# RWKV layer on one core: the reload of x issued behind the sixteen transfers of v instead of ahead of them

**Profiler page.** How to read it: one execution, slowest core, us unless ns; L and a number is a source line. 1 busy time by engine, 2 the same in 40 slices (tenths; PEclk the granted TensorE clock), 3 DMA queues, 4 the chain that set the end, 5 groups by cost and what they waited for, 6 DMA issues and landing times.

```text
span 855.1 us, 20141 instructions
## 1 busy us (share of the span) xinstructions
PE 747.3 (87%) x8616; PEld 522.7 (61%) x8616; DVE 506.6 (59%) x782; ACT 320.3 (37%) x602; POOL 359.4 (42%) x208
## 2 busy tenths in 40 slices
PE   4597779998799988998799987999799987999777
PEld 3475466846666565746667566756667565745743
DVE  2443873587637963488536973479546873466541
ACT  1021283317432472316532383315632273415311
POOL 1004634573255532673455632674444732573000
PEclk9688899999999998999899998999899998999979
DMA  6701000200011000201001000100002000100000
GB/s 194 325 1 26 1 9 2 50 21 14 3 33 18 25 8 2 51 2 32 2 20 31 25 8 2 45 8 31 3 1 50 26 8 2 23 3 26 3 0 25
DMA packets 29442, 24.81 MB, mean 29 GB/s; under 512 B 22128, under 2 KB 23984, under 8 KB 28336
## 3 DMA queue, kind: packets, MB, share of 16 engines
q1 hardware_dynamic: 29360, 23.54, 9.5%
HBM read 14.09 MB, written 4.19 MB: 21 GB/s over the span
## 4 chain that ended last, share of the span: by engine, by line
PE 70%; DVE 10%; issue 9%; ACT 5%; POOL 4%; DMA 2%; SPq 0%; DVEq 0%; POOLq 0%; ACTq 0%
PE FB L487 21%; PE BAB L699 7%; PE FB L495 7%; PE FA L738 6%; PE FA L717 6%; PE FB L524 4%; PE BAB L677 3%; PE FA L547 3%; DVE half L1144 3%; PE BAB L613 3%; PE BAB L657 2%; POOL pp L421 2%; DMA thR<-thB 2%; DVE half L1160 2%; PE BAB L479 2%
## 5 line engine op out<-in xcount | busy, mean ns | idle before, releaser
L390 POOL TENSOR_TENSOR xmix<-xmix,sx 128x1024 f32<-128x1024 f32 x28 | 67.6, 2414 | 185.7 <-ACT xmix L839 185.7
L421 POOL TENSOR_TENSOR pp<-rT,kT 128x2048 f32<-128x2048 f32 (+1 forms) x32 | 108.6, 3404 | 43.8 <-DVE rT L1079 24.4
L487 PE MATMUL FB<-xmix,wk_s 128*128 128x256 f32 x256 | 72.6, 447 | 3.3 <-issue 3.3
L437 POOL TENSOR_TENSOR acc<-acc,half 128x512 f32<-128x512 f32 x32 | 45.3, 1416 | 55.7 <-DVE half L1160 53.5
L411 POOL TENSOR_TENSOR pp<-half,kT 128x1024 f32<-128x1024 f32 x8 | 21.3, 2665 | 111.4 <-ACT rT L827 111.4
L392 POOL TENSOR_TENSOR xmix<-xmix,xnT 128x1024 f32<-128x1024 f32 x28 | 66.4, 2373 | 2.2
L487 PEld LDWEIGHTS FB<-xmix,wk_s 128*128 128x128 f32 x256 | 57.3, 229 | 14.6 <-issue 4.5
L1160 DVE TENSOR_REDUCE half<-half 128x256 f32<-128x2048 f32 (+2 forms) x32 | 64.5, 2016 | 0.6
L487 PE MATMUL FB<-xmix,wg_s 128*128 128x256 f32 x256 | 64.3, 401 | 0.0
L487 PEld LDWEIGHTS FB<-xmix,wg_s 128*128 128x128 f32 x256 | 48.6, 197 | 22.5 <-issue 16.4
L717 PE MATMUL FA<-vexp,fk_s 128*128 128x256 f32 x256 | 59.6, 393 | 2.7 <-DVE vexp L1290 2.7
(11 more groups left out here) (124 smaller groups left out, 1342.2 us busy)
## 6 DMA issues: line engine op xcount, KB each, us to landing
xt<-x SPq DMA_DIRECT2D x8, 512.0 KB, 3.7
vp<-vT SPq DMA_DIRECT2D x128, 32.0 KB, 1.9
out<-vexp SPq DMA_DIRECT2D x8, 512.0 KB, 2.8
wk_s<-wk SPq DMA_DIRECT2D x1, 1024.0 KB, 6.8
wv_s<-wv SPq DMA_DIRECT2D x1, 1024.0 KB, 8.8
wr_s<-wr SPq DMA_DIRECT2D x1, 1024.0 KB, 10.9
wg_s<-wg SPq DMA_DIRECT2D x1, 1024.0 KB, 12.9
wo_s<-wo SPq DMA_DIRECT2D x1, 1024.0 KB, 14.9
```

The costliest lines, as they stand in the source:

```text
L390: nc.gpsimd.tensor_tensor(slot, slot, sx[:], ALU.mult).then_inc(s_["mixm_ready"], 1)
L421: ins = nc.gpsimd.tensor_tensor(pp[:, i % 2, 0:size].rearrange("p (n i j) -> p n i j", i=m, j=m), spread(r.unsqueeze(3), 3, m), spread(k.u ...
L437: nc.gpsimd.tensor_tensor(a, a, added(i).rearrange("p (n m) -> p n m", m=m), ALU.add).then_inc(s_["acc_ready"], 1)
L487: ins = nc.tensor.matmul(dst[:, c * L:(c + 1) * L], weight[:, q, c * P:(c + 1) * P], src[:, q, :], start=(q == 0), stop=(q == C - 1))
```

**Starting point.**

- time, median of three runs: 854.35 us (854.35 to 857.14)
- the profiled execution: 857.14 us, span 855.1 us
- PE busy: 747.3 us (87%)
- DVE busy: 506.6 us (59%)
- POOL busy: 359.4 us (42%)
- ACT busy: 320.3 us (37%)
- chain that ended last: PE 70%, DVE 10%, issue 9%, ACT 5%, POOL 4%, DMA 2%
- SyncE's time to issue the sixteen vp transfers, in the six repeats with a reload: 10.33, 10.35, 11.53, 10.35, 11.87, 10.32 us
- that issue begins at: 155.48, 251.79, 350.76, 446.95, 545.50, 641.33 us
- mean granted TensorE clock: 0.941 of full speed

**Reference program.**

```python
xn = _ln(x, ln1_w, ln1_b)                     # x is (8, 256, 512)
sx = _token_shift(xn, state[:, i1])
x5 = xn[:, :, None] + sx[:, :, None] * (maa_stack + xxx)
w = exp(-exp(time_decay + tanh(x5[:, :, 1] @ decay_w1) @ decay_w2))
r, k, v = x5[:, :, 3] @ Wr.T, x5[:, :, 0] @ Wk.T, x5[:, :, 2] @ Wv.T
def step(s, rkvw):                            # scanned over the 256 tokens
    a = k_t[:, :, :, None] * v_t[:, :, None, :]
    out = einsum('bhk,bhkd->bhd', r_t, u * a + s)
    return (a + w_t[:, :, :, None] * s, out)
x = x + att * g @ Wo.T                        # att: outs, group-normed; this x is x1
...
x = x + rr * (kk @ ffn_Wv.T)
```

**Change tried.** In `sync`, in every place where a reload of x stands ahead of a `prime` (the sixteen vp transfers), the two change places. `prime(b)` waits for v of row b, `reload(b, par)` for both halves of x1 of row b-2. The waits themselves, the transfers and the other engines stay as they are.

```diff
             turn(1)
+            prime(1)
             reload(2, 0)
-            prime(1)
             store(0)
             with sp.Fori(0, PAIRS - 1) as j:
                 turn(2 * j + 2)
+                prime(2 * j + 2)
                 reload(2 * j + 3, 1)
-                prime(2 * j + 2)
                 store(2 * j + 1)
                 turn(2 * j + 3)
+                prime(2 * j + 3)
                 reload(2 * j + 4, 0)
-                prime(2 * j + 3)
                 store(2 * j + 2)
             turn(B - 2)
+            prime(B - 2)
             reload(B - 1, 1)
-            prime(B - 2)
             store(B - 3)
```

**Effect.** Run time went up by 0.61%.

The changed kernel takes 859.14 us (median of 11 runs, 858.03 to 862.81) against 854.45 us for the kernel before, run beside it (median of 11, 852.72 to 857.25). The ratio is 1.0061, with a 95% interval of 1.0042 to 1.0081: slower by some 5 us, which is 0.6%. The ratios in this document are estimated from all the runs and are not the quotients of the two medians.

The account below looks back on a forecast made before the run. TensorE and VectorE hand each other the chain of waits; SyncE's queue matters only when data land later than VectorE asks. Losses of 2 x 0.9 + 4 x 0.4 = 3.4 us gave 857.5 us, range 853.8 to 863.5.

Parts of the forecast that it names:

- The early transfers buy nothing: SyncE's queue: vp transfers start about 2.4 us earlier, without gain, since vp's first use at 366.29 waited for TensorE.
- When x lands: SyncE's reload: issued at about 359.9 instead of 350.33, lands 3.7 us later near 363.6; statistics of x begin 4.4 us late.
- The feared landing 1.5 us slower: Reload behind sixteen small-piece transfers lands some 1.5 us later than 3.7; six repeats lose 9 us more, 866 us.
- The slack takes up most of it: VectorE: 2.40 us idle leaves the first decay step 2.1 us late; 1.19 us idle before the multiply takes up more.
- What is left at the end: VectorE passes 0.9 us to the chain in two repeats with long issues, an estimated 0.4 us in the other four.
- The likeliest case, within 0.5%: Whole kernel: time stays within 0.5% of the kernel before; chance 0.57.

**Why the prediction was right, and which term it left out.**

**The outcome and its cause.** The change made the kernel slower, from 854.45 to 859.14 us (ratio 1.0061, interval 1.0042 to 1.0081), because the reload of x is issued behind sixteen transfers and lands after VectorE is free for it. VectorE waited 21.8 us for x in the six repeats with a reload, where it had not waited for it before. Slack took up most of that. What each repeat lost is read from the stretch between VectorE's second addition of x1 (L1271) and the next L524 matmul on TensorE: 1.07 us on average, 6.4 in sum. With the sixteen transfers started as early as in the changed kernel, but the reload issued behind the fourth of them, the kernel took 856.07 us against 854.67 (ratio 1.0007, interval 0.9992 to 1.0022). With the transfers held back until x1 was ready, and so the reload 2 us later still, it took 868.78 us. In these kernels the time follows the landing of x and not the start of the sixteen transfers.

**The early transfers buy nothing: right.** v's copy released them 2.4 us earlier relative to x1, as forecast. Their first use had been waiting for TensorE and not for them, and the kernel with early transfers and an early reload was no faster.

**When x lands: right.** The forecast, for the repeats with the longest issues, was a reload issued 11.5 us after v is ready, 3.7 us to land, and statistics of x that begin 4.4 us later. In the third repeat they began 13.98 us after the second x1 addition instead of 9.76, 4.2 us later. The feared landing 1.5 us slower, which would have made 866 us, did not come: the median from issue to landing was 3.7 us in the changed kernel as before.

**The slack takes up most of it: right in kind.** With the reload behind the twelfth transfer VectorE waited 1.20 us for x in the fourth repeat and the stretch stayed at 45.16 us. There the idle 2.2 us before the first decay step, which waits for GpSimd's product, paid for it. In the third repeat of that kernel a wait of 3.02 us was covered too: the first multiply with vp still waited 0.69 us for TensorE.

**What is left at the end: a term was left out.** The prediction let 0.9 us through in the two repeats with long issues and 0.4 us in the other four, 3.4 us in sum. The traces have 1.16 and 1.13 us in the two, and 1.16, 1.27, 1.00 and 0.71 in the four. Since the two long ones differ by up to 0.44 us between kernels without any late x, the four show the miss best. The step that failed was to follow VectorE alone, and to pass on only what was left behind the idle time before the multiply, as if nothing behind it could grow. That part by itself came to less than forecast: the multiply began 0.15 to 0.66 us late, 2.6 us in sum. The rest came through GpSimd. VectorE's first decay step also releases GpSimd's second product, of 2.36 us. That product started 15.6 to 15.8 us after the x1 addition before and 16.7 to 17.7 us after it in the changed kernel. Before, it was over, or within 0.1 us of it, when VectorE came to the norm of x. In the changed kernel it still ran, and the norm pair took 1.52 to 2.25 us instead of 0.99, which adds 4.4 us in sum. Here are the product and the pair in the third repeat, of the kernel before and then of the kernel after:

```profile
365.18 2.35 POOL L421 TENSOR_TENSOR pp<-rT,kT 128x1024 f32<-128x1024 f32 x1 [0.77 <-DVE rT L1079]
368.03 0.99 DVE L1002 TENSOR_SCALAR kvs<-xt,mv,rs 128x512 f32<-128x512 f32 x2
```

```profile
370.72 2.36 POOL L421 TENSOR_TENSOR pp<-rT,kT 128x1024 f32<-128x1024 f32 x1
372.30 1.53 DVE L1002 TENSOR_SCALAR kvs<-xt,mv,rs 128x512 f32<-128x512 f32 x2
```

In the fourth repeat the multiply was 0.57 us late and the stretched pair added 0.54, so the second decay step was 1.10 us late and the stretch 1.00 us longer. The first two repeats had the longest pairs, 1.97 and 2.25 us. There the late x held up GpSimd as well: the addition of eps and the reciprocal root for the new x stand ahead of the product in GpSimd's order, and the product began 0.53 and 0.79 us after the first decay step had ended, instead of 0.1. With the norm moved beside a 3.8 us product in the same changed kernel, the pair took 3.61 to 3.63 us and ended just after the product, so the overlap is what stretches it. That the kernel would lose only the 2.6 us without the overlap is worked out and not run.

In the Trainium skill, the page "SBUF — State Buffer", section "Who interferes with whom", has GpSimd share a pair of SBUF ports with VectorE, and lets a `tensor_scalar` in a two-port mode be blocked for the whole of a GpSimd instruction. By that rule, the trace agrees: the norm is a `tensor_scalar`, the product had begun before it, and its pair ends 0.74 us after the product, whether 1.5 or 3.6 us after its own start. That this `tensor_scalar` runs in such a mode no run here shows.

**Range and chances.** The prediction's sum is 3.4 us where the ratio gives 5.2 (0.0061 of 854.45); its 857.5 us stands 3.15 us above the 854.35 of the kernel before. The measured 859.14 us lies in the range of 853.8 to 863.5. The likeliest case, within 0.5%, was missed by a little: 1.0061 lies just beyond it, and the interval from 1.0042 reaches into it. The missing size is the GpSimd term. That the total still fell into the range is owed to the width of the range and not to that term.

**What to carry to other kernels.**

In a queue of transfers that one engine issues in order, put first what is needed first, and count the issue time of what stands ahead: here sixteen transfers held the queue for 10.3 to 11.5 us, though they landed 1.9 us (median) after their issue. Slack found as idle time before one instruction covers only that instruction's own chain; follow each semaphore that the late work releases to the other engines, and look for pairs of instructions on VectorE and GpSimd that come to overlap when one of them moves.

**What the runs showed of the hardware.**

A GpSimd `tensor_tensor` on SBUF held back a VectorE `tensor_scalar` until it ended: 0.99 us for a pair became 3.61 to 3.63 us beside a product of 3.83 to 3.84 us, and 1.52 to 2.25 us beside one of 2.36 us. In all these repeats the product had begun first, and the pair ended 0.73 to 0.75 us after it.

It may also go the other way. GpSimd's tiny addition of eps (L362, two elements a partition) took 0.19 us in the kernel before; in the second repeat of the kernel after it took 1.83 us, where it came to lie beside VectorE's three multiplies of the first decay step. First GpSimd's timeline of the kernel after, then VectorE's:

```profile
266.87 1.83 POOL L362 TENSOR_TENSOR ve<-mv,eps_s 128x2 f32<-128x2 f32 x1 [1.28 <-DVE mv L997]
```

```profile
266.71 0.74 DVE L1084 TENSOR_TENSOR ktok<-wT 128x512 f32<-128x512 f32 x1
267.35 0.70 DVE L1074 TENSOR_TENSOR kT<-kT,wT 128x512 f32<-128x512 f32 x1
267.95 0.70 DVE L1079 TENSOR_TENSOR rT<-rT,wT 128x512 f32<-128x512 f32 x1
```

It ends at 268.70, just after the third multiply at 268.65: here it seems to have waited for three VectorE instructions in a row, not for one. In the other five repeats it took 0.19 to 0.82 us. That was read from the trace and not tried by itself.
